# Projecting one channel block ahead of the depthwise convolution in a transformer layer

## The edit

`hsc` becomes two buffers, used by the parity of the block. The body of the block loop is split into `w1_block` (projection and eviction) and `conv_block` (convolution, Silu, max and min, store), and the projection of block c + 1 is issued on all engines before the convolution of block c. PSUM buffers and `hsb` stay as they were.

```diff
-        hsc = _ph.enter_context(nc.sbuf_tensor(_un("hsc"), [128, T + 2], BF16))
+        hsc2 = [_ph.enter_context(nc.sbuf_tensor(_un("hsc2"), [128, T + 2], BF16))
+                for _ in range(2)]
...
+            hscuse = [0, 0]
...
-                for c in range(HC):
+                hval = {}
+
+                def w1_block(c):
+                    nonlocal mmi
+                    hs_ = hsc2[c % 2]
                     for j in range(NT512):
...
                         sv.wait(V, hscz)
+                        st.wait(V, hscuse[c % 2])
                         pwv[slw] = sv.inc(V.tensor_tensor(
-                            hsc[:, 1 + j * 512:1 + (j + 1) * 512], pwx[slw][:],
+                            hs_[:, 1 + j * 512:1 + (j + 1) * 512], pwx[slw][:],
                             c1f[:, j * 512:(j + 1) * 512], op=OP.mult))
-                    hval = sv.v
+                    hval[c] = sv.v
+
+                def conv_block(c):
+                    nonlocal mmi, mm_prev, spillv
+                    hs_ = hsc2[c % 2]
                     for j in range(NT512):
                         slc = j % 2
-                        sv.wait(TE, hval)
-                        sv.wait(TE, dgv)
+                        sv.wait(TE, hval[c])
+                        if c == 0:
+                            sv.wait(TE, dgv)
...
-                                      hsc[:, tap + j * 512:tap + j * 512 + 512],
+                                      hs_[:, tap + j * 512:tap + j * 512 + 512],
                                       start=(tap == 0), stop=(tap == 2))
                         cmm = st.inc(_ins)
+                        hscuse[c % 2] = cmm
...
+                w1_block(0)
+                for c in range(HC):
+                    if c + 1 < HC:
+                        w1_block(c + 1)
+                    conv_block(c)
```

More of the change, by code:

```diff
@@ L925, in build_nc @@
                         ident[:], convw_s[:, c * 3 + j3:c * 3 + j3 + 1], None, op0=OP.mult))
-            V.memset(hsc[:, 0:1], 0.0)
-            hscz = sv.inc(V.memset(hsc[:, T + 1:T + 2], 0.0))
+            V.memset(hsc2[0][:, 0:1], 0.0)
+            V.memset(hsc2[0][:, T + 1:T + 2], 0.0)
+            V.memset(hsc2[1][:, 0:1], 0.0)
+            hscz = sv.inc(V.memset(hsc2[1][:, T + 1:T + 2], 0.0))
             spillv = 0
             mm_prev = 0
+            hscuse = [0, 0]
             for s in range(NSEQ):
```

## The program it belongs to

```python
h = bit_linear(x, w1)                              # 1024 -> 4096
h = depthwise_conv1d(h.transpose(0, 2, 1), conv_w, conv_b)   # 3 taps, padding 1
h = h.transpose(0, 2, 1)
h = jax.nn.silu(h)
return bit_linear(h, w2)                           # 4096 -> 1024
```

## Where the time went without the edit

| what | value |
|---|---|
| time, median of 2 runs | 5330.36 us (5314.97 to 5345.74) |
| profiled execution, its time and its span | 5298.36 us, 5296.7 us |
| PE, DVE, ACT busy in the span | 2940.8, 2021.8, 1944.3 us |
| the changed stage, first sequence | about 3685 to 4079 us of the span |
| the changed stage, second sequence | about 4150 to 4548 us of the span |
| projection eviction (L966), Silu (L984), max or min (L989, L990) | 0.69, 0.69, 1.22 us each |
| store of `hsb`, median from issue to landing | 2.6 us |

### Its profile

One profiled execution on the slowest core, in us unless ns is written; L12 is line 12 of the kernel. 1 busy time (PEld: TensorE's weight loads), 2 busy tenths in 40 slices (PEclk: granted clock), 3 DMA queues, 4 the chain that ended last, 5 costly groups with the idle time before them and its releaser, 6 DMA issues. The chain is left out here.

```text
span 5296.7 us, 42335 instructions; the slowest of 8 cores (5275.6 to 5296.7 us)
## 1 busy us (share of the span) xinstructions
PE 2940.8 (56%) x12366; PEld 1059.6 (20%) x12366; DVE 2021.8 (38%) x3236; ACT 1944.3 (37%) x2427; POOL 139.3 (3%) x246
## 2 busy tenths in 40 slices
PE   0000455677776331455777775332886678366677
PEld 0000222111111111222111111111332233122233
DVE  3434212244444445221344435444434344243433
ACT  0001344767665122344767665121221122043322
POOL 0000000000000000001000000000000000100000
PEclk9999888888888665787888787666999899688888
DMA  7574010100000122001000000213110111322332
GB/s 236 196 243 137 35 42 36 37 16 27 14 16 2 58 80 76 36 36 41 32 16 27 14 16 2 74 64 123 44 43 38 56 44 44 123 88 88 103 108 80
DMA packets 140104, 343.42 MB, mean 65 GB/s; under 512 B 42405, under 2 KB 75237, under 8 KB 135782
## 3 DMA queue, kind: packets, MB, share of 16 engines
q1 hardware_dynamic: 108330, 206.18, 11.8%
q0 software_dynamic: 31552, 134.53, 7.2%
HBM read 218.87 MB, written 117.60 MB: 64 GB/s over the span
## 5 line engine op out<-in xcount | busy, mean ns | idle before, releaser
L693 ACT ACTIVATE ptil<-sc,negM 128x1024 bf16<-128x1024 f32 x1024 | 1053.9, 1148 | 466.6 <-PE sc L623 464.9
L704 PE MATMUL accA<-ptil,dch 128*65 128x512 bf16 x1024 | 448.0, 437 | 248.3 <-DVE tmpB L724 247.3
L620 PE MATMUL sc<-qch,kch 64*128 64x512 bf16 x1024 | 417.9, 408 | 74.5 <-DMA dch<-vd_sp 25.2
L623 PE MATMUL sc<-qch,kch 64*128 64x512 bf16 x1024 | 428.7, 419 | 0.0
L706 PE MATMUL accB<-ptil,dch 128*65 128x512 bf16 x1024 | 424.8, 415 | 0.0
L717 DVE COPY lbufA<-accA 1x512 f32<-1x512 f32 x64 | 43.8, 685 | 825.5 <-PE accB L706 809.0
L1152 PE MATMUL p2a<-w2q,ring 128*128 128x512 bf16 x1024 | 239.9, 398 | 180.1 <-DVE outt L1169 154.7
L984 ACT ACTIVATE hsb<-pcA,convb_s 128x512 bf16<-128x512 f32 x128 | 88.2, 689 | 615.3 <-PE pcA L976 615.3
L157 ACT ACTIVATE stat<-stat 128x1 f32<-128x1 f32 x128 | 26.1, 204 | 673.9 <-DVE stat L152 673.9
L958 PE MATMUL pwA<-xqd,w1q 128*128 128x512 bf16 x1024 | 244.7, 382 | 46.9 <-DVE hsc L966 46.9
L862 PE MATMUL pw<-ident,xqtm 128*128 128x128 bf16 x256 | 32.3, 305 | 389.7 <-DVE xqtm L853 389.7
(11 more groups left out here) (213 smaller groups left out, 4491.8 us busy)
## 6 DMA issues: line engine op xcount, KB each, us to landing
xr<-x SPq DMA_DIRECT2D x64, 512.0 KB, 4.3
hs_sp<-hsb SPq DMA_DIRECT2D x64, 512.0 KB, 2.6
ring<-hs_sp SPq DMA_DIRECT2D x8, 4096.0 KB, 15.2
wstg<-w1t SPq DMA_DIRECT2D x4, 4096.0 KB, 21.3
wstg<-w1t POOLq DMA_DIRECT2D x4, 4096.0 KB, 25.0
wstg<-w2t SPq DMA_DIRECT2D x4, 4096.0 KB, 21.9
wstg<-w2t POOLq DMA_DIRECT2D x4, 4096.0 KB, 28.0
x_sp<-x2t SPq DMA_DIRECT2D x32, 512.0 KB, 2.7
```

Source lines behind the costliest of these rows:

```text
L620: TE.matmul(sc[sl][:, 0:512], kc_[0:64, kt * 128:(kt + 1) * 128], qc_[0:64, qc * 512:(qc + 1) * 512], start=True, stop=True, tile_position ...
L623: smmv[g] = st.inc(TE.matmul(sc[sl][:, 512:1024], kc_[64:128, kt * 128:(kt + 1) * 128], qc_[64:128, qc * 512:(qc + 1) * 512], start=True, ...
L693: expv[pl] = ss.inc(S.activation(ptil[pl][:], sc[sl][:], AF.Exp, bias=negM[:, p:p + 1], scale=1.0))
L704: TE.matmul(accA[:], dc4[:, kt, 0:65], ptil[pl][:, 0:512], start=(kt == 0), stop=(kt == NKT - 1))
```

## Measured

| | kernel before | look-ahead kernel |
|---|---|---|
| first timing, median | 5320.61 us (5295.55 to 5345.74, 10 runs) | 5209.4 us (5204.25 to 5283.64, 11 runs) |
| second timing, median | 5298.82 us (5290.68 to 5330.12, 11 runs) | 5218.33 us (5202.43 to 5267.94, 6 runs) |
| profiled execution, span | 5296.7 us | 5206.8 us |
| the stage, first projection to last min: first and second sequence | 404.0 us, 404.0 us | 360.1 us, 359.6 us |

A forecast was written before the change was run, and what follows sets the result against it. The prediction took TensorE at its full clock level, with holes in its stream, as the limit. Filling holes saves 93 us, sequence ends cost 10 us: net 83 us, 5330 to 5247 us, range 5210 to 5285 us.

The forecast's parts named there:

- 64 x 1.46 = 93 us: Before each block's convolution: the next block's projection fills the 1.46 us hole in TensorE's stream; 93 us go.
- The limit: First feed-forward stage, about 397 us per run: TensorE at full level bounds it, PE busy 318.80 of 398.00 us.
- What was said to stay: In each block, the convolution still waits once for a Silu, the third projection tile for max and min, 0.88 us.
- one way to fail: Holes also pace ScalarE and VectorE: 5330 us, or 5460 with 2 us more per block; slower by over 2%: 0.03.
- the second buffer: Second hsc buffer in the stage: claimed to cost nothing, as were the extra memsets.
- 10 us for the ends of the two sequences: Two convolutions stand back to back at each sequence's end, the second's Silu waiting for hsb: 10 us lost in all.
- 6 us per sequence: At each sequence's end, the last block's Silu must wait until hsb is free: 6 us lost.
- 1 us for a max/min wait less: At each sequence's end, the second block no longer has a max/min hole: 1 us credited per sequence.
- within 2%: Whole kernel: time changes by no more than 2%, chance 0.84; faster by over 2% was given 0.13.

## Review

### Why the prediction was right in its mechanism and low in its size

**Main cause.** In the kernel before, each of the 64 channel blocks left TensorE without work for 1.46 us between its last projection tile and its convolution, because the convolution waited for the last eviction of the same block. The look-ahead fills that hole with the next block's projection: the period of a block fell from 12.40 to 10.94 us, 64 x 1.46 = 93 us, and the two sequences of the stage from 404.0 us each to 360.1 and 359.6 us, 88 us together. What the ends of the sequences take back of the 93 us is told below. With the order and both buffers kept and only that wait put back, the kernel took 5298.66 us, as long as before (ratio 0.9994 [0.9965, 1.0023]).

**The limit was read rightly.** The prediction took TensorE at its full clock as the limit of the stage, with holes in its stream. Afterwards PE was busy for 89% of the stage's windows instead of 80%, at a granted clock of 1.00, and the time fell by the size of the holes. One projection tile of eight matmuls still costs 1.73 us, 216 ns each. The Trainium skill's page "TensorE: Matmul & The Clock Gate", section "Wait — 56ns, not 53.3ns?", gives 215.7 ns from start to start for 512 columns at the warm clock; the trace agrees with its 216 ns, so what was left to gain lay between the tiles and not in them.

**What was said to stay, stayed.** The prediction held that the convolution would still wait once for a Silu (0.39 us idle before and after) and the third projection tile for max and min (0.73 us idle before, 0.72 after). Both are unchanged. It also named one way to fail: the holes might pace ScalarE and VectorE too, and come back as a longer wait for max and min or for the store of `hsb`. That did not happen: ScalarE waited for that store twice in the whole run, once at the end of each sequence, 5.7 us in all.

**The buffer is not the gain.** The prediction gave the second buffer neither a cost nor a gain. With two buffers in the old order the kernel took 5304.07 us, a ratio of 0.9993 to the kernel before. Nor is the look-ahead the only way: with one buffer, the old order and waits by tile instead of by block, the kernel took 5216.76 us, and the first sequence 357.2 us. What counted was that TensorE had something to do that did not depend on the newest eviction; the first two convolution tiles of the same block serve as well.

**The step that was off: 10 us for the ends of the two sequences.** The prediction charged 6 us per sequence for the Silu of the last block, which must wait until `hsb` is free, and credited 1 us for a max/min wait less. The delay itself was sized well: from the start of block 30's convolution to the end of the last min it took 4031.84 - 4019.09 = 12.75 us, against 6.74 us between a convolution's start and the end of its min before, so 6.0 us more. (What ended the Silu's wait was the store of `hsb`, at 4026.12, 0.3 us behind the end of the min that the prediction named.) What the prediction left out is that most of block 30's convolution is merely moved there: its four tiles and their Silu wait, 10.94 - 4 x 1.73 - 0.88 = 3.1 us, no longer stand between two projections. Net of both credits some 2 us per sequence were to be charged and not 5.

The trace agrees once the start of a sequence is left aside. All in all, the look-ahead's sequences are 2.9 and 2.6 us longer than those of the kernel with waits by tile, which has the same period and no such end. The timeline of the first sequence, its first three projection tiles and its last min (start and duration in us), with the look-ahead and then with waits by tile:

```profile
3671.76 3.59 PE L966 MATMUL pwA<-xqd,w1q 128*128 128x512 bf16 x8
3675.15 3.17 PE L966 MATMUL pwB<-xqd,w1q 128*128 128x512 bf16 x8
3678.16 1.89 PE L966 MATMUL pwA<-xqd,w1q 128*128 128x512 bf16 x8
...
4030.62 1.22 DVE L1005 TENSOR_TENSOR mincc<-mincc,hsb 128x2048 bf16<-128x2048 bf16 x1
```

```profile
3686.76 3.52 PE L959 MATMUL pwA<-xqd,w1q 128*128 128x512 bf16 x8
3690.11 1.89 PE L959 MATMUL pwB<-xqd,w1q 128*128 128x512 bf16 x8
3691.84 1.89 PE L959 MATMUL pwA<-xqd,w1q 128*128 128x512 bf16 x8
...
4042.75 1.22 DVE L990 TENSOR_TENSOR mincc<-mincc,hsb 128x2048 bf16<-128x2048 bf16 x1
```

The two tiles ahead of the third took 6.40 us in the one and 5.08 us in the other, at a mean granted clock of 0.53 and 0.67, so part of the time at the 1.2 GHz level (0.50); that is 1.3 of the 2.9 us. (In the kernel before they took 4.80 us.) From the third tile to the end of the last min the sequence took 353.7 us with the look-ahead and 352.1 us with waits by tile, 1.6 us more. In the second sequence that difference is 2.8 us, and 1.3 us of it lie in the last two convolution tiles of the look-ahead kernel, which after 2.72 us without work ran 1.44 and 1.49 us instead of 0.81, at a granted clock of 0.66 (in the first sequence, after 2.71 us without work, it had not fallen). So the ends cost some 3 us and not 10. The longer time at the lower clock, at the start of the first sequence and the end of the second, for which the prediction had no term, took another 3 us. The net gain of the stage is 88 us and not 83.

With the wait put back alone, the kernel had been expected 5 to 10 us above the kernel before, for the same ends; its span was 3.1 us below. The ends cost it little, as shown, and it has 62 holes of 1.42 us where the kernel before has 64 of 1.46 us, 5 us less.

**The rest of the miss is not the change's.** The first timing gave 5209.4 us, 38 us below the 5247 us predicted and just below the low end of the range, 5210 us. Of the 38 us, 8 are the size of the gain (91.3 us between the lowest times, and not 83). The other 30 are the starting point: the prediction subtracted from 5330 us, the median of two runs, which is 35 us above the lowest time of the kernel before (5295.55 us), while the median of the look-ahead kernel lies 5 us above its lowest. The profiled execution of the kernel before took 5298.36 us; from there the same sum gives 5215 us, 6 us off. In the second timing the gain was 80 us (ratio 0.9821), and the profiled spans differ by 89.9 us. The forecast of 1.6% with 0.84 for "within 2%" fits the second ratio, 1.8%; the first, 2.1%, lies on the other side of the bound, and the intervals of both contain 2%. Why the kernel before scattered more widely in the first timing was not followed up.

### What to carry to other kernels

When the limiting engine's rows show the same short idle time at every turn, look for the newest result that it waits for, and count the hole from start to start (1.46 us here), not by the idle time in brackets alone (1.30 us). The Trainium skill's page "Perfetto Trace Analysis", section "Optimization Strategy", gives the first part of this: find the gaps on the limiting engine, then the semaphore behind each, then make that dependency come sooner; in the trace of the kernel before one such wait stood behind 83.8 us of gaps. Before adding a buffer and a look-ahead, check whether the wait is wider than the data needs: here waiting by tile instead of by block gave the same period with one buffer and no cost at the ends.

### What had not been expected

A wait that is put back costs what its hole measures, and not what the first median of two kernels said: 62 holes of 1.42 us are 88 us, and with them the kernel took 89 and 80 us more than the look-ahead kernel in its two timings. The first medians of before and after had differed by 111 us, with the kernel before ranging over 50 us in its ten runs. On a program of this length the period of a repeated block in the trace (12.40 and 10.94 us) is the steadier measure.

Closing the holes did not change the clock: in the windows of the stage (3700 to 4010 us) every one of the eight cores was granted 1.00 before and after the change, with PE busy for 247 to 249 of 310 us before and 276 to 278 us after.
